# Output projection joined to the attention block, half of its row statistics moved to the scalar engine

**Profile.** The page is one execution under the profiler, slowest core; times in us unless marked ns, Lnnn a source line. Parts: engine busy times, 40 slices in busy tenths (PEclk is TensorE's granted clock), DMA queues, the critical chain, the costliest instruction groups (busy, mean ns, idle before and its releaser), DMA issues. The chain is left out here.

```text
span 1567.4 us, 34410 instructions
## 1 busy us (share of the span) xinstructions
PE 1402.3 (89%) x14598; PEld 579.5 (37%) x14598; DVE 1266.1 (81%) x1303; ACT 871.8 (56%) x962; POOL 919.7 (59%) x697
## 2 busy tenths in 40 slices
PE   4799999659999999999999999999959949993997
PEld 2344444313333333333333333333324424441443
DVE  7776777388888888888888888888628969999786
ACT  4233322217676767667676667676743448763453
POOL 7232111038888888888888888888844569900000
PEclk9899999889999999999999999999989969996999
DMA  9565656570332133303331233210037616553885
GB/s 295 154 213 191 194 167 194 148 191 9 86 82 62 39 85 83 85 24 77 89 81 46 56 86 83 66 35 19 23 118 252 234 50 248 239 215 133 320 299 214
DMA packets 126921, 207.06 MB, mean 132 GB/s; under 512 B 11956, under 2 KB 65204, under 8 KB 125248
## 3 DMA queue, kind: packets, MB, share of 16 engines
q1 hardware_dynamic: 119616, 187.73, 38.7%
q0 software_dynamic: 3424, 8.95, 1.8%
q10 hardware_dynamic: 3744, 8.39, 1.5%
HBM read 124.29 MB, written 72.35 MB: 125 GB/s over the span
## 5 line engine op out<-in xcount | busy, mean ns | idle before, releaser
L718 POOL TENSOR_TENSOR x<-x 128x512 f32<-128x512 f32 x512 | 672.8, 1326 | 143.0 <-ACT x L768 136.5
L802 DVE TENSOR_REDUCE row_max<-ring 128x1 f32<-128x1024 f32 x512 | 610.1, 1214 | 113.0 <-PE ring L620 110.9
L768 ACT ACTIVATE x<-ring 128x1024 f32<-128x1024 f32 x512 | 513.9, 1024 | 235.4 <-PE ring L682 234.4
L644 PE MATMUL o_acc<-x,v 128*32 128x512 f32 x2048 | 264.2, 592 | 3.2 <-ACT x L768 2.3
L682 PE MATMUL ring<-ffn_w_int 128*32 128x512 f16 x2560 | 194.0, 380 | 5.9 <-DVE row_max L802 5.9
L620 PE MATMUL ring<-ffn_w_int 128*32 128x512 f16 x2560 | 193.8, 379 | 6.1 <-DVE row_max L802 6.1
L620 PE MATMUL ring<-x 128*32 128x512 f16 x1536 | 119.3, 392 | 28.3 <-DMA v<-scratch_V 16.7
L653 PE MATMUL sum_acc<-x,ones 128*32 128x512 f32 x1024 | 132.1, 592 | 1.5 <-POOL x L718 1.5
L1172 PE MATMUL hid<-xqT,ffn_w_int 128*128 128x512 bf16 x512 | 121.2, 394 | 8.4 <-ACT xqT L1202 7.6
L1381 PE MATMUL down<-ffn_w_int,hq 128*128 128x512 bf16 x512 | 115.0, 386 | 14.6 <-ACT hq L1367 14.6
L682 PEld LDWEIGHTS ring<-ffn_w_int 128*32 128x32 f16 x2560 | 63.1, 96 | 152.3 <-DVE row_max L802 79.0
(11 more groups left out here) (183 smaller groups left out, 2028.3 us busy)
## 6 DMA issues: line engine op xcount, KB each, us to landing
scratch_G<-gelu SPq DMA_DIRECT2D x56, 512.0 KB, 2.6
g_in<-scratch_G SPq DMA_DIRECT2D x28, 1024.0 KB, 6.0
x<-in_ctxT SPq DMA_DIRECT2D x8, 1024.0 KB, 7.2
x<-in_x SPq DMA_DIRECT2D x8, 1024.0 KB, 9.0
scratch_V<-x SPq DMA_DIRECT2D x32, 256.0 KB, 3.1
v<-scratch_V SPq DMA_DIRECT2D x16, 512.0 KB, 8.4
out<-x POOLq DMA_DIRECT2D x7, 1024.0 KB, 7.3
ffn_w_int<-scratch_QH SPq DMA_DIRECT2D x20, 256.0 KB, 4.0
```

Source lines behind the costliest of these rows:

```text
L644: last = nc.tensor.matmul(oacc[h * DK:(h + 1) * DK], v[buf][:, kt, h * DK:(h + 1) * DK], prob[:, s % 2, h, part], tile_position=(0, h * DK ...
L718: nc.gpsimd.tensor_tensor(pair[:, s % 2, h], prob[:, s % 2, h, 0], prob[:, s % 2, h, 1], ALU.add).then_inc(pair_done, 1)
L768: nc.scalar.activation(prob[:, s % 2, h], ring[slot][:], ACT.Exp, scale=SM_SCALE).then_inc(exp_done, 1)
L802: nc.vector.tensor_reduce(mraw[:, i:i + 1], ring[slot][:], AX.XY, ALU.max).then_inc(max_done, 1)
```

**Old kernel.**

| | us |
|---|---|
| time, median of 3 runs (lowest to highest) | 1571.48 (1570.73 to 1572.92) |
| time of the profiled execution | 1569.23 |
| its span, first to last instruction | 1567.4 |
| PE, DVE, ACT, POOL busy in the span | 1402.3, 1266.1, 871.8, 919.7 |
| attention's last matmul of the ones (L653) starts | 1154.95 |
| output projection on PE (L954), first to last start | 1168.26 to 1252.80 |
| first matmul of `stage_up` (L1232) | 1263.61 |

**Reference program.**

```python
x = x + tanh(g_xattn) * xattn(layernorm(x), ctx)          # softmax(Q K^T / sqrt(32)) V, then Wo and bo
x = x + tanh(g_ffn)   * ffn(layernorm(x))                 # see below
def _qlinear(x, W, b):
    xq, sx, zx = _affine_quantize(x)                      # needs min and max over the whole tensor
    wq, sw = _sym_quantize(W)                             # round(W / (max|W| / 127)), clipped
    return einsum(xq - zx, wq) * (sx * sw) + b
ffn(x) = _qlinear(gelu(_qlinear(x, W1, b1)), W2, b2)
```

**Modification.**

`stage_output` is no stage of its own any more. Its buffers and semaphores are made ahead of the attention block (`OutputBuffers`), its instructions follow those of attention on each engine without a block's end between them, its PSUM banks are those of attention, and the loops over batches are written out. The attention result is loaded into the room of the Wk and Wv parts (`w_hi`, `w_lo`), which the earlier stage no longer needs. The first two loads of it stand in SP's list in the last group, ahead of the last two stores; the first two loads of the feed-forward weights stand in ACT's list in the third group (t == 2), where DVE also computes the weight scale; POOL's reduction over the partitions stands at the start of attention.

The statistics are shared out. Of each chunk's four tiles the last two keep `bn_stats` and `bn_aggr` on DVE. For the first two ACT sums the tile with an accumulated Copy, scales the sum to the mean, and sums the squared differences with an accumulated Square (`first_statistics`). These six instructions for each chunk stand in ACT's list behind the weight work of the batch, two chunks at a time. The square root at the end is two instructions, one for each kind of tile.

```diff
--- before.py
+++ after.py
...
                 if prepare:
                     max_rows(t + 1, (buf + 1) % NB, 0)
+                else:
+                    for s in range(2):
+                        sp.wait_ge(o_stored[s], 32 * (GROUPS // B + 1))
+                        out.load_o(sp, d, 0, s)
                 store(t, 0)
...
-            for hf in range(2):
-                sp.wait_ge(o_stored[hf], 32 * (GROUPS + 1))
+            out.sync(nc, sp, d, k, o_stored)
...
+            pe.wait_ge(exp_done, SU * (GROUPS + 1))
+            out.tensor(nc, pe, k, banks, {6: (o_taken, 2 * GROUPS), 7: (sums_taken, 2 * GROUPS)})
...
+            out.weight_maximum(nc, pool)
             for i in range(2):
                 pool.wait_ge(x_loaded[i], 16)
                 add_output_bias(nc, k, i)
             steps(pool, body)
+            out.gpsimd(nc, pool, k)
...
+                        if t == 2 and s < 2 and h == 1:
+                            out.load_w(act, d, 0, s)
...
+            out.scalar(nc, act, d, k)
...
+                if t == 2:
+                    out.weight_scales(nc, dve, k)
...
+            nc.vector.tensor_reduce(out.w_max[:], k.w_top[:], AX.X, ALU.max).then_inc(out.w_max_ready, 1)
+            dve.sem_inc(out.x2_ready, 8)
...
+            out.vector(nc, dve, k, banks)
...
-def stage_output(nc, d, k):
...
-            stage_output(nc, d, k)
```

More of the change, by code:

```diff
@@ L465, in stage_attend @@
     with ExitStack() as ctx:
+        out = OutputBuffers(nc, ctx, k)
         sb = lambda n, s, t: ctx.enter_context(nc.sbuf_tensor(n, s, t))
@@ L494, in stage_attend @@
         dacc = ctx.enter_context(nc.psum_tensor("sum_acc", [P, HALF], F32))
+        banks = [r[:, j] for r in ring for j in range(2)] + [oacc[:], dacc[:]]
         loaded = [sem(f"group_loaded{i}") for i in range(NB)]
@@ L894, in stage_output @@
[L894 to L898, removed]
@@ L923, in _ @@
[L923 to L936, removed]
-                    pool.wait_ge(x_loaded[s], 16 * (b + 1))
-                    add_output_bias(nc, k, s).then_inc(xb_ready, 1)
-            for s in range(2):
-                clip_w(B - 1, s)
@@ L958, in _ @@
-        @block.scalar
-        def _(act):
-            out = k.w_int[:].rearrange("p i (b n) -> p i b n", b=B)
-            def load(b, s):
-                act.dma_start(w[:, s] if s == 0 else w[:, s].rearrange("p (c e) -> p c e", e=D), ffn_piece(d, b, s)).then_inc(w_loaded[s], 16)
-            def quarter(b, more):
-                for s in range(2):
-                    act.wait_ge(w_loaded[s], 16 * (b + 1))
-                    nc.scalar.activation(w[:, s], w[:, s], ACT.Identity, scale=w_inv[:, s:s + 1], bias=k.magic[:, 0:1]).then_inc(w_rounded, 1)
-                for s in range(2):
-                    act.wait_ge(w_clipped, 2 * b + s + 1)
-                    nc.scalar.activation(out[:, s, bass.ds(b, 1)].rearrange("p b n -> p (b n)"), w[:, s], ACT.Identity,
-                                         bias=k.minus_magic[:, 0:1]).then_inc(w_done, 1)
-                    if more:
-                        hold(act, w_done, 2 * b + s + 1, act_passed)
-                        load(b + 1, s)
-            act.wait_ge(o_in[0], 32)
-            for s in range(2):
-                load(0, s)
-            nc.scalar.activation(spare[:], k.eps[:], ACT.Sqrt)
-            act.wait_ge(w_inv_ready, 1)
-            with act.Fori(0, B - 1) as b:
-                quarter(b, True)
-            quarter(B - 1, False)
-            act.wait_ge(aggr_done, TILES)
-            nc.scalar.activation(std[:], mv[:, :, 1], ACT.Sqrt, bias=k.eps[:, 0:1]).then_inc(std_ready, 1)
-            nc.scalar.activation(spare[:], k.eps[:], ACT.Gelu)
@@ new lines, in tensor @@
+    def tensor(self, nc, pe, k, banks, free):
+        pe.sem_inc(self.projected, 8)
+        for b in range(B):
+            for s in range(2):
+                n = 2 * b + s
+                pe.wait_ge(self.o_in[s], 32 * (b + 1))
+                for t in range(4):
+                    pe.wait_ge(self.x2_ready, 4 * n + t + 1)
+                    if b == 0 and 4 * s + t in free:
+                        pe.wait_ge(*free[4 * s + t])
+                    for g in range(GH):
+                        a, al = self.oh[:, s, g, t * P:(t + 1) * P], self.ol[:, s, g, t * P:(t + 1) * P]
+                        for part, (l, r) in enumerate(((a, k.wh), (a, k.wl), (al, k.wh))):
+                            last = nc.tensor.matmul(banks[4 * s + t], l, r[:, 3, g], start=(g == 0 and part == 0),
+                                                    stop=(g == GH - 1 and part == 2))
+                    last.then_inc(self.projected, 1)
```

183 lines of the change are left out of this document (87 added, 96 removed).

**Outcome.** Change in run time: -0.64%.

| | before | after |
|---|---|---|
| median of 5 runs (lowest to highest), us | 1571.78 (1570.73 to 1574.61) | 1559.45 (1557.56 to 1566.79) |
| time and span of the profiled execution | 1569.23, 1567.4 | 1566.79, 1565.0 |
| last attention pass on PE starts | 1154.95 | 1160.75 |
| from there to the last projection pass | 97.85 | 83.67 |
| from there to DVE's reciprocal behind the square root | 106.61 | 93.99 |

The ratio is 0.9936, 95% interval 0.9914 to 0.9957: 12.3 us faster at the median; 1559.45 measured, 1560.3 predicted. Two more sets of runs of the same kernel gave 0.9923 [0.9904, 0.9943] and 0.9907 [0.9892, 0.9922].

A forecast was written before the change was run, and what follows sets the result against it. PE was taken to pace the output work, with 12 us idle at the stage's head and 8 us to shorten at its tail. 1569.23 - 11.7 + 0.5 = 1558.0, plus 2.25 for the median: 1560.3 us, range 1555.2 to 1567.5.

The forecast's parts named there:

- The head: Start of the output stage: PE's 12.3 us idle goes, and 1.9 us of slow clock with it, 14.1 in all.
- DVE's end: DVE's statistics in the tail: two of four bn_stats fewer per chunk, ending at 1244.6 instead of 1261.2.
- S: ACT's time for its six statistics instructions of one chunk, bounded by 2.8 and 6.2 us, taken as 3.7.
- less 0.1 of overlap: Deduction of 0.1 us for neighbouring ACT instructions overlapping, within the 3.7 us for one chunk's statistics.
- The end of the stage: ACT's last square root ends at 1234.8 + 4S + 0.2 = 1249.8 instead of 1261.53, 11.7 us gained.
- the anchor: ACT's next round after the third quarter's last conversion and load issue: shifts by 14.1, from 1240.08 to 1226.0.
- the ring: ACT and POOL waiting on each other each batch, 13.4 + 2S against PE's 20.7; costs 0.2 at S = 3.7.
- Attention: Work moved into attention (POOL's reduction, two load issues, scale steps): costs 0 to 1.2 us, 0.5 taken.
- One of my signs of being wrong: The forecast was to be wrong if, among other signs, attention's end lay more than 1 us later than 1156.
- The sum: Whole kernel: 1569.23 - 11.7 + 0.5 = 1558.0, and 1560.3 as median, which is 2.25 above the profiled execution.
- the one with DVE at the end: Rival: DVE, not ACT, ends the stage, S 3.0 or less, time 1555.0 to 1557; chance 0.09.
- The ring and the slower case: Rivals: ACT-POOL ring takes the gain back, S 4.6 to 5.5, chance 0.09; slower than before, S above 5.6, chance 0.05.

The follow-up runs named there:

- The late loads: The changed kernel with the output stage's first loads of attention's result put back behind attention's last store: 1570.65 us, ratio to before 1.0001.
- the yardstick: The changed kernel run again unaltered, on the chip of three follow-up kernels: 1557.19 us (1555.68 to 1561.37).
- the doubled statistics: The changed kernel with ACT's six statistics instructions per chunk run twice: 1579.70 us, ratio to before 1.0062.
- e4_memsets: The changed kernel with POOL's long fills in stage_project held until DVE's five mask instructions are done: 1557.73 us, ratio to before 0.9901.

**Why the prediction was right.**

*The head*: 12.3 + 1.9 = 14.1 predicted, 97.85 - 83.67 = 14.2 measured. From the first to the last projection pass it is 84.54 before and 82.67 after: 1.87 of clock. The late loads show that this is where the gain comes from.

*DVE's end*: 1244.6 predicted; 1250.28 - 5.80 = 1244.5. DVE waits for ACT, as said.

*S*: 3.7 predicted, 3.06 measured: mis-sized, and not in its parts. The ten instructions of a block last 2 x 0.62 + 2 x 0.71 + 4 x 0.19 + 2 x 0.20 = 3.8 (means over the 16 of each), as I had worked out from the earlier trace rows with the accumulator writings at 0.20. What failed is "less 0.1 of overlap": it is 0.7, since nine of the ten start up to 0.10 before the one ahead of them has ended, the reading of an accumulator included (1251.72 against 1251.19 + 0.63). The first doesn't: it waits on a semaphore for the last Square of the block ahead and starts 0.09 behind its end (1251.19 against 1250.91 + 0.19). Four blocks at 0.64 less are 2.6 us. The Trainium skill (page "ScalarE: Activation LUTs", section "What ACT_TABLE_LOAD costs") says that neighbours overlap by about 93 ns, and the trace agrees for the reading of an accumulator too; I had used it for the estimate beside my own and allowed 0.1 in my own term. That estimate was added up wrong: by the figures of this page of the Trainium skill the six instructions are 3.0 less five or six overlaps, an estimated 2.5 and not 2.7.

*The end of the stage*: 1249.8 predicted, 1254.70 - 5.80 = 1248.9 measured; with 3.06 the formula gives 1247.0. The rest is the anchor, the other term that was mis-sized: the step "so it shifts by the same 14.1" took the load of x at its old duration. ACT went on behind the third quarter's load issue at 1234.17 - 5.80 = 1228.4, not 1226.0, because POOL's bias of chunk 6 started late, behind chunk 4's last residual on DVE and the load of x:

```profile
1213.76 0.75 DVE L1030 SCALAR_TENSOR_TENSOR x<-ring,gate_up,ctxT_hi 128x512 f32<-128x512 f32 x1 [1.84 <-PE ring L972]
...
1225.11 4.54 POOL L892 TENSOR_TENSOR ctxT_hi<-ctxT_hi,bo_rows 128x2048 f32<-128x2048 f32 x1 [1.08 <-DMA ctxT_hi<-in_x]
```

1225.11 - 5.80 = 1219.3 stands for the 1230.70 - 14.1 = 1216.6 of the earlier trace rows. The load of x takes longer now: from chunk 4's last residual (1213.76 + 0.75) to the bias 10.6 us, 7.8 before, 9.1 in the yardstick. ACT had issued a 1 MB load of weights 1.2 us ahead of it, 4.2 before and 2.2 in the yardstick; whether that is the reason wasn't tried. Two errors of opposite sign left 0.9: 2.6 of S and 0.2 of the ring, against 1.9 (2.4 at the anchor, less 0.5 of shorter handovers). That the end came out so near is luck; the head and the engine that ends the stage are not.

*Attention*: 0.5 predicted, within 0 to 1.2. From its first load to its last pass it takes 844.23 before, 844.10 in the profile after and 842.48 in the yardstick: no cost that these executions show. One of my signs of being wrong came up all the same: attention's end lies 5.8 us later than before in the profile after. It is late from its first load on (316.65 against 310.72), because `stage_project` began late, and the yardstick is 2 us earlier than before.

*The sum*: 11.7 predicted for the stage, 12.6 in this profile and 14.0 in the yardstick; 12.3 to 14.2 at the medians. The 14.2 of the head are the whole gain, less 0.2 to 1.6 that ACT's end gives back. Of the rivals, the one with DVE at the end had its border drawn too high: S came out near its 3.0, and ACT still ended 3.0 to 4.5 us behind DVE, since 1234.8 + 4S is under 1244.6 only for S below 2.45. The ring and the slower case lie where they were put, as the doubled statistics show. Left open is why behind the reciprocal the twelve profiles of after and its variants need 306.9 to 310.4 us and the one of before 305.8. Unlike the ratios this sets many profiles against a single one of before.

**What to carry to other kernels.**

Find out what the loads ahead of a stage wait for before touching its engines: with the first loads back behind the last stores the medians kept nothing of this change, and the redistribution of work was worth nothing. Give work to an idle engine only after adding up its ring: with four blocks in series and a ring that falls behind twice, each microsecond there cost seven. When work is moved to an engine that waits in the middle, put it where that engine waits, not behind: that brought the stage's end 3.2 us forward in the traces, though the medians alone don't separate it.

**What the runs showed of the hardware.**

An activation with `accum_out` is two instructions in the trace; the second, `ACTIVATION_READ_ACCUMULATOR`, takes 0.19 us and adds about 0.10 to the chain.

Three VectorE `tensor_scalar` instructions from SBUF to SBUF that started while a GpSimd fill ran ended 0.54 us behind the fill, whatever they take alone: 0.87 us became 4.07. It holds the other way too: a fill that started during one of them took 3.94 us (L215 and L216 above), the same fills with the three out of the way 3.50 (`e4_memsets`). The Trainium skill (page "SBUF — State Buffer", section "Who interferes with whom") says of a VectorE instruction in a 2-port perf mode and a GpSimd one that whichever issues first holds the shared port pair for its whole instruction; the trace agrees for these three, if they ran in such a mode, which it doesn't show. DVE's L419, which has two inputs, took 2.27 us beside a fill in before (at 16.74) and 2.27 without one in the profile after (at 28.31), so not every VectorE instruction waits.
